# GpSimd's indirect transfers written out chunk by chunk, with each transfer's index column named directly

### What does this kernel compute?

```python
def layer0(x, weights, src, dst):              # three edge convolutions, each over a wider x
    for W, b in weights:
        xi, xj = x[dst], x[src]
        msg = relu(concat([xi, xj - xi]) @ W + b)
        agg = segment_max(msg, dst, N)
        x = concat([x, where(isfinite(agg), agg, 0)], axis=-1)
    return max(x.reshape(N, 64, 4), axis=-1)

x = layernorm(x + layer0(x, ...))
msgs = edge_weight[:, None] * x[dst]           # row = src, col = dst
agg = segment_sum(msgs, src, N)
out = agg @ weight + bias
out = out / max(norm(out), 1e-12)
return layernorm(x + out)
```

### Which lines change?

GpSimd's part of the five stages becomes plain Python loops over all 98 chunks, so every instruction is written out and every wait is for a constant. `window` and `idx_w` go, with the 125 copies and their semaphore. `index` now names the column of the whole index tile that belongs to the chunk. The `nop`s behind the waits go too. The last stage and the other engines' programs stay. `at_chunk(l, n)`, which `index` calls now, is `n` for l of 0 and 2 and `97 - n` otherwise.

```diff
--- before.py
+++ after.py
@@ -53,7 +53,6 @@
 HI = -(-N // P)
 HB = HI // 2
 NB = -(-HI // P)
-WINDOWS = -(-NCH // 4)
 Z_REP = 2
 Z_LATE = 3
 DUMMY = N + 1
@@ -162,7 +161,6 @@
         zero = sb("zero", [P, 1])
         mask = sb("mask", [P, TPC, P])
         dummy_f = sb("dummy_f", [P, 1])
-        idx_w = sb("idx_w", [P, 2, 4 * TPC], I32)
 
         work_words = 18432
         work = sb("work", [P, work_words])
@@ -339,7 +337,6 @@
         c_memset, c_zero, c_nat, c_wts, c_pool = sem("c_memset"), sem("c_zero"), sem("c_nat"), sem("c_wts"), sem("c_pool")
         c_din = sem("c_din")
         c_v, c_same, c_rows, c_out, c_tr, c_dst = sem("c_v"), sem("c_same"), sem("c_rows"), sem("c_out"), sem("c_tr"), sem("c_dst")
-        window_ready = sem("window_ready")
         x_got, x_put = [sem(f"x_got{u}") for u in range(4)], [sem(f"x_put{u}") for u in range(4)]
         h_free, h_made, h_v, h_pe, h_tr, h_pos, h_out = (sem(f"h_{t}") for t in ("free", "made", "v", "pe", "tr", "pos", "out"))
         b_in, b_out = [sem(f"b_in{u}") for u in range(4)], [sem("b_out0"), sem("b_out1")]
@@ -493,103 +490,78 @@
             gp.wait_ge(c_dst, 1)
             gp.nop(nofuse=True)
 
-            def window_chunks(n):
-
-                return min(4, NCH - n // 4 * 4) if isinstance(n, int) else 4
-
-            def window(column, l, n, k, v, use):
-
-
-                if v % 4 == 0:
-                    c = window_chunks(n)
-                    first = n if l in (0, 2) else (NCH - c) - n
-                    gp.tensor_copy(idx_w[:, v // 4, 0:c * TPC], column[:, bass.ds(first * TPC, c * TPC)]).then_inc(window_ready, 1)
-                    gp.wait_ge(window_ready, use * WINDOWS + 2 * k + v // 4 + 1)
-                    gp.nop(nofuse=True)
-
-            def index(l, n, v, j):
-
-                at = v % 4 if l in (0, 2) else window_chunks(n) - 1 - v % 4
-                return bass.IndirectOffsetOnAxis(ap=idx_w[:, v // 4, at * TPC + j:at * TPC + j + 1], axis=0)
+            def index(column, l, n, j):
+
+                at = at_chunk(l, n) * TPC + j
+                return bass.IndirectOffsetOnAxis(ap=column[:, at:at + 1], axis=0)
 
             def fetch(out_, table, rows_, done):
                 gp.indirect_dma_start(out_, None, table[:, :], rows_).then_inc(done, 16)
 
-            def gather_x(n, k8, v):
-                u, k = v % 4, 2 * k8 + v // 4
-                stored(gp, x_put[u], n, k, depth=4)
-                gp.nop(nofuse=True)
-                window(dst_g, 0, n, k8, v, 0)
+            def gather_x(n):
+                u = n % 4
+                stored(gp, x_put[u], n, n // 4, depth=4)
                 for j in range(TPC):
-                    fetch(xi[u][:, j * F:(j + 1) * F], x, index(0, n, v, j), x_got[u])
-
-            stepped(gp, [(gather_x, 0)], NCH, 8)
+                    fetch(xi[u][:, j * F:(j + 1) * F], x, index(dst_g, 0, n, j), x_got[u])
+
+            for n in range(NCH):
+                gather_x(n)
             phase_end(gp, 1)
 
 
-            def gather0(n, k8, v):
-                u = v % 4
+            def gather0(n):
+                u = n % 4
                 freed(gp, q0["t_ready"], n, depth=4)
                 freed(gp, q0["taken"], n, depth=4)
-                gp.nop(nofuse=True)
-                window(src_g, 0, n, k8, v, 1)
                 for j in range(TPC):
-                    fetch(fx3(u)[:, j, F:P + 2], xpos, index(0, n, v, j), e_got[u])
-
-            stepped(gp, [(gather0, 0)], NCH, 8)
+                    fetch(fx3(u)[:, j, F:P + 2], xpos, index(src_g, 0, n, j), e_got[u])
+
+            for n in range(NCH):
+                gather0(n)
             phase_end(gp, 2)
 
 
             for l in (1, 2):
                 s = q12[l]
 
-                def gather(n, k8, v):
-                    u = v % 4
+                def gather(n):
+                    u = n % 4
                     freed(gp, s["t_ready"], n, depth=4)
-                    gp.nop(nofuse=True)
-                    window(pos_g[l - 1], l, n, k8, v, l + 1)
                     for j in range(TPC):
-                        fetch(fx3(u)[:, j, F:P], tables[l - 1], index(l, n, v, j), e_got[u])
-
-                stepped(gp, [(gather, 0)], NCH, 8)
+                        fetch(fx3(u)[:, j, F:P], tables[l - 1], index(pos_g[l - 1], l, n, j), e_got[u])
+
+                for n in range(NCH):
+                    gather(n)
                 phase_end(gp, l + 2)
 
 
 
-            def add(m, w, j):
-                if j >= 2 or not isinstance(m, int) or m > 0:
+            def add(m, j):
+                if m > 0 or j >= 2:
                     gp.wait_ge(q3["d_add"][j % 2], 16 * (2 * m + j // 2))
-                    gp.nop(nofuse=True)
-                gp.indirect_dma_start(agg_d[j % 2][:, :], bass.IndirectOffsetOnAxis(ap=add_i[w][:, j:j + 1], axis=0),
-                                      ga[w][:, j * G:(j + 1) * G], None, compute_op=ALU.add).then_inc(q3["d_add"][j % 2], 16)
-
-            def scatter(n, k8, v):
-                u, k = v % 4, 2 * k8 + v // 4
-                z = (u - Z_LATE) % 4
-                some_y = not isinstance(n, int) or n < NCH
-                some_z = not isinstance(n, int) or n >= Z_LATE
-                if some_y:
+                gp.indirect_dma_start(agg_d[j % 2][:, :], bass.IndirectOffsetOnAxis(ap=add_i[m % 4][:, j:j + 1], axis=0),
+                                      ga[m % 4][:, j * G:(j + 1) * G], None, compute_op=ALU.add).then_inc(q3["d_add"][j % 2], 16)
+
+            def scatter(n, j):
+                u = n % 4
+                gp.indirect_dma_start(y1_d[:, :], index(dst_s, 3, n, j), yy[u][:, j * F:(j + 1) * F], None,
+                                      bounds_check=N - 1, oob_is_err=False).then_inc(q3["d_y"][u], 16)
+
+            for n in range(NCH + Z_LATE):
+                m = n - Z_LATE
+                if n < NCH:
                     gp.wait_ge(q3["y_ready"], 2 * n + 2)
-                    stored(gp, q3["d_y"][u], n, k, 64, 4)
-                    gp.nop(nofuse=True)
-                    window(dst_s, 3, n, k8, v, 4)
-                if some_z:
-                    gp.wait_ge(q3["ga_ready"], n - Z_LATE + 1)
-                    gp.wait_ge(q3["add_i"], n - Z_LATE + 1)
-                    gp.nop(nofuse=True)
+                    stored(gp, q3["d_y"][n % 4], n, n // 4, 64, 4)
+                if m >= 0:
+                    gp.wait_ge(q3["ga_ready"], m + 1)
+                    gp.wait_ge(q3["add_i"], m + 1)
                 for j in (0, 2):
-                    if some_z:
-                        add(n - Z_LATE, z, j)
-                        add(n - Z_LATE, z, j + 1)
-                    if some_y:
-                        for q in (j, j + 1):
-                            gp.indirect_dma_start(y1_d[:, :], index(3, n, v, q),
-                                                  yy[u][:, q * F:(q + 1) * F], None, bounds_check=N - 1,
-                                                  oob_is_err=False).then_inc(q3["d_y"][u], 16)
-
-            stepped(gp, [(scatter, 0)], NCH, 8)
-            for n in range(NCH, NCH + Z_LATE):
-                scatter(n, n // 8, n % 8)
+                    if m >= 0:
+                        add(m, j)
+                        add(m, j + 1)
+                    if n < NCH:
+                        scatter(n, j)
+                        scatter(n, j + 1)
             for u in range(4):
                 gp.wait_ge(q3["d_y"][u], 64 * ((NCH + 3 - u) // 4))
             for q in range(2):
```

### What did one profiled run look like?

The page is one execution under the profiler, slowest core; times in us unless marked ns, Lnnn a source line. Parts: engine busy times, 40 slices in busy tenths (PEclk is TensorE's granted clock), DMA queues, the critical chain, the costliest instruction groups (busy, mean ns, idle before and its releaser), DMA issues.

```text
span 3813.8 us, 47030 instructions
## 1 busy us (share of the span) xinstructions
PE 1874.8 (49%) x7096; PEld 994.9 (26%) x7096; DVE 2242.1 (59%) x4346; ACT 863.4 (23%) x1716; POOL 2812.5 (74%) x2590
## 2 busy tenths in 40 slices
PE   4970006777767676688788643333333333330000
PEld 1220002222223333323222333333333333330000
DVE  5980007777757777667777754444444444442996
ACT  0003205555533333311111111111111111111342
POOL 5777766777757777677777588888888888886775
PEclk9985558888778888866766555555555555555555
DMA  4629826666667877767777533333333333324995
GB/s 168 216 56 355 297 58 165 173 182 184 168 156 206 201 202 202 186 190 199 204 204 204 124 62 57 57 57 56 56 56 56 57 55 55 53 35 145 371 371 204
DMA packets 547285, 581.60 MB, mean 152 GB/s; under 512 B 332692, under 2 KB 351039, under 8 KB 547246
## 3 DMA queue, kind: packets, MB, share of 16 engines
q1 hardware_dynamic: 215530, 247.18, 22.2%
q10 hardware_dynamic: 212548, 260.06, 20.0%
q0 software_dynamic: 119168, 73.96, 15.3%
HBM read 336.87 MB, written 235.06 MB: 150 GB/s over the span
## 4 chain that ended last, share of the span: by engine, by line
POOL 34%; issue 31%; DMA 16%; PE 8%; DVE 6%; POOLq 2%; ACT 1%; SPq 1%; ACTq 0%; DVEq 0%
POOL work L516 22%; DMA agg<-work 8%; POOL agg L563 6%; POOL y_d L586 5%; DMA work<-table,idx_w 3%; PE psum L1013 1%; DMA work<-xpos,idx_w 1%; PE psum L1002 1%; DVE psum L1384 1%; DVE psum L1369 1%; PE psum L967 1%; PE psum L1014 1%; PE psum L970 1%; DMA xl<-work 1%; DMA work<-in_x_dram,idx_w 1%
## 5 line engine op out<-in xcount | busy, mean ns | idle before, releaser
L516 POOL DMA_INDIRECT work<-table,idx_w x784 | 741.1, 945 | 269.6 <-issue 225.2
L563 POOL DMA_INDIRECT agg<-work x392 | 654.7, 1670 | 138.1 <-issue 125.3
L1237 DVE TENSOR_TENSOR_SCAN work<-work,psum 64x512 f32<-64x512 f32 x485 | 606.5, 1265 | 200.5 <-PE psum L1014 139.0
L975 PE MATMUL psum<-ident,work 64*128 64x64 f32 x1960 | 246.0, 267 | 792.3 <-DVE work L1237 789.2
L586 POOL DMA_INDIRECT y_d<-work,idx_w x392 | 413.5, 1055 | 120.0 <-issue 95.3
L516 POOL DMA_INDIRECT work<-in_x_dram,idx_w x392 | 380.0, 969 | 134.9 <-issue 111.9
L975 PEld LDWEIGHTS psum<-ident,work 64*128 64x128 f32 x1960 | 186.2, 168 | 1112.5 <-issue 1112.5
L516 POOL DMA_INDIRECT work<-xpos,idx_w x392 | 370.6, 945 | 135.0 <-issue 110.3
L1341 DVE TENSOR_TENSOR work<-src_f,work 128x4 int32<-128x4 f32 x98 | 16.1, 165 | 557.3 <-DMA agg<-work 556.1
L1013 PE MATMUL psum<-work,ident 128*128 128x512 f32 (+1 forms) x392 | 285.2, 818 | 17.7 <-DVE work L1237 17.5
L959 PE MATMUL psum<-ident,work 128*128 128x128 f32 x392 | 77.7, 332 | 427.5 <-ACT work L729 326.5
(11 more groups left out here) (148 smaller groups left out, 3359.5 us busy)
## 6 DMA issues: line engine op xcount, KB each, us to landing
work<-same_d SPq DMA_DIRECT2D x392, 128.0 KB, 3.3
xl<-agg SPq DMA_DIRECT2D x96, 520.0 KB, 7.6
work<-in_x_dram ACTq DMA_DIRECT2D x72, 512.0 KB, 5.2
agg<-fill ACTq DMA_DIRECT2D x49, 520.0 KB
agg<-fill ACTq DMA_DIRECT2D x98, 260.0 KB
xpos<-work ACTq DMA_DIRECT2D x48, 528.0 KB, 4.8
part_d<-work ACTq DMA_DIRECT2D x98, 256.0 KB
table<-work ACTq DMA_DIRECT2D x196, 128.0 KB
```

Source lines behind the costliest of these rows:

```text
L516: gp.indirect_dma_start(out_, None, table[:, :], rows_).then_inc(done, 16)
L563: gp.indirect_dma_start(agg_d[j % 2][:, :], bass.IndirectOffsetOnAxis(ap=add_i[w][:, j:j + 1], axis=0), ga[w][:, j * G:(j + 1) * G], None, ...
L975: last = nc.tensor.transpose(bank[:, j * F:(j + 1) * F], rows_t[0:F, j * P:(j + 1) * P], ident[0:F, 0:F])
L1237: v.tensor_tensor_scan(back(out_[0:F, :], l), back(flags[0:F, :], l), back(data[0:F, :], l), start, ALU.add, ALU.max).then_inc(done, 1)
```

### How fast was the old version?

| | before |
|---|---|
| time, median of 3 runs | 3817.47 us (3816.94 to 3819.71) |
| the profiled execution | 3815.6 us, span 3813.8 us |
| GpSimd (POOL) busy | 2812.5 us, 74% of the span |
| VectorE (DVE) busy | 2242.1 us, 59% |
| TensorE (PE) busy | 1874.8 us, 49% |
| ScalarE (ACT) busy | 863.4 us, 23% |
| granted TensorE clock, mean | 0.644 of full speed |
| chain that ended last | POOL 34%, issue 31%, DMA 16%, PE 8%, DVE 6% |

### What was predicted before the run?

The prediction took GpSimd to bound the kernel where the change acts: 70 us from the gathering stages plus 24 from the scattering stage make 94, less 6 gives about 88, so 3,729 us, range 3,715 to 3,765.

### Did it help?

Run time went down by 2.1%.

| | before | after |
|---|---|---|
| time, median | 3817.20 us (4 runs) | 3735.58 us (3730.44 to 3737.34, 4 runs) |
| ratio to before | | 0.9787, 95% interval 0.9775 to 0.9799 |
| span of the profiled execution | 3813.8 us | 3735.5 us |

The kernel is 81.6 us faster. These are lines of the page after; L499 is now the gather, L542 the add and L547 the scatter of the fifth stage.

What follows compares the result with a forecast made beforehand.

Steps and rivals of the forecast that it cites:

- The terms for the stages: GpSimd's five stages: removing 125 copies saves 70 us in four gathering stages and about 24 us in the scattering stage, at most 94.
- the 6 us taken off for the first stage and the tails: Deducted from 94 us: first-stage gathers sometimes wait for other things, and the stages' tails belong to other engines; leaves about 88.
- the whole 0.70 us a copy: Gathering stages: after a copy the next gather starts about 1.0 us after the last ended, against 0.30 elsewhere.
- The loop costs nothing to remove: GpSimd's loops: code written out ahead of the loop has the same 0.30 us gaps as the loop's body.
- the written-out stretch: Transfers at 1,095 us, already written out ahead of the loop, with 0.30 us gaps like the loop's body at 1,154 us.
- The feared price of straight code: All 2,352 written-out transfers: fetching adds 0.05 us each, 118 us, giving about 3,841 us; chance of a slower kernel 0.04.
- The four gathering stages, 70 us: Stages one to four: 100 copies removed at 0.70 us each give 70 us.
- The statement that the transfers stay as they are: GpSimd's indirect transfers in all five stages: they remain at the same number and form.
- The fifth stage, 24 us: Scattering stage: the gap around a copy is about 1.3 us against 0.30, so 25 copies give about 24 us.
- The milder loss: Late fourth stage: TensorE's clock falls from 0.66 to 0.50, its busy time exceeds the gathers', losing some 10 to 20 us.

### Why was the prediction right in the total, and where its steps missed?

**The total.** 3,729 us were forecast, a gain of 88; 3,735.6 us were measured, a gain of 81.6 (ratio 0.9787, 0.9775 to 0.9799). Some of that closeness is luck. The terms for the stages came to 94 us and the stages gave 77.1; the 6 us taken off for the first stage and the tails cover a part of this, though the first stage gave the most of the five, 17.1 us, and the tails changed by about 1 us. The kernel was bound by GpSimd's row of indirect transfers through all five stages: the stretches from the first to the last transfer of a stage shrank by 77.1 us and the span by 78.3. The time between the transfers, copies included, fell by 101 us in those stretches, and the transfers took 24 us longer.

**The main cause.** Each of the 125 copies had a wait behind it, and behind the wait a `nop` that stands alone. That nop was most of the price. With copies, waits and nops put back but everything still written out, the kernel took 3,810.1 us, 0.9997 of the time before. With the same copies and waits and no nops it took 3,747.6 us, and in the gathering stages the idle time behind a copy was 0.27 us and not 0.77. The two ratios are 64 us apart, made up of roughly 48 us for 96 copies inside the four gathering stages, 14 us for eight gaps of 2.0 us that came only with copies and nops together, and 3 us in the fifth stage. The copies with their plain waits, which the change also removes, make up the remaining 12 to 16 us. The prediction put the whole 0.70 us a copy down to the copy and its wait and did not price the nop; the sum is the same, since the change removes all three.

The traces fit one reading. A transfer that carries its own wait can be made ready while the copy runs. A nop alone holds GpSimd's sequencer, the part that reads its instructions, until the copy has landed, and the next transfer is read and prepared only then: the nop is recorded 0.03 us after the copy's end, and the transfer starts 0.72 us after the nop. What fills the 0.72 us is not in the trace, so the preparing is argued and not shown. Behind waits that were met long ago the same nops are hidden: with nops behind all the other waits and no copies the kernel took 3,730.3 us, no more than the changed kernel. No run put back the nop behind the copy's wait alone; that it is the one that costs follows from these runs and from the place of the 0.72 us. The Trainium skill says this of the two kinds of instruction: by "Perfetto Trace Analysis", section "Sequencer Loop", an engine instruction is pushed into a queue and then waits for its semaphores, and by "PSUM — Partial Sum Buffer", section "Engine vs sequencer instructions", a nop is executed on the sequencer itself. The 0.77 us with the nop and the 0.27 us without it agree with both.

**The loop costs nothing to remove.** That was right, and the reason given for it too, that the written-out stretch had the gaps of the loop's body: written out alone, the kernel kept its time (ratio 0.9997, 0.9988 to 1.0007). The feared price of straight code did not come: the gaps stayed at 0.30 us over 2,352 transfers, all but five of those inside the stages.

**The four gathering stages, 70 us.** They gave 64.1 us. For the third stage the terms are: 24 gaps at a copy shrank by 0.68 us each, 16.3 us (the 25th copy lies ahead of the stage's first gather); two gaps of 2.0 us fell to 0.3, 3.5 us, which the prediction had not seen; and the gathers themselves took 369.6 us before and 373.2 us after, which gave 3.6 us back. The statement that the transfers stay as they are missed that last term, some 14 us over the 1,568 gathers. Its cause is open. The eight gaps of 2.0 us gave 14 us too, so two terms that were not foreseen cancel: by luck the copies' share and the measured gain are both near 64 us.

**The fifth stage, 24 us.** It gave 13.0 us. This step was wrong. I took the gap around a copy as pure loss, 1.3 us against 0.30. The gaps did shrink by 23.6 us, but the transfers between them took 10.6 us longer, mainly because the gap around a copy also moved the transfers against VectorE's scan. An add that starts under that scan takes about 2.1 us and not 1.6. There were 66 such adds before, none of them among the eight transfers behind a copy, and 86 after, spread evenly. With the scan cut to 32 of its 512 columns no add was long, and the written-out kernel's fifth stage was 26.4 us shorter than the loop kernel's, close to the 24 us that I had worked out. So the collision took the other half. The same effect shows where only the nops changed, in the two written-out kernels with copies: 88 long adds without nops, 65 with them. The idle time behind a copy of the fifth stage was 0.28 us without and 0.95 us with them, and the stage moved by just 2.9 us (1,324.2 to 1,327.1).

**TensorE.** The milder loss that I had named, that its clock falls from 0.66 to 0.50 of full speed late in the fourth stage, did not happen: from 1,850 to 2,050 us the granted clock was 0.67 after, and TensorE was busy for 179 of the 200 us; over the whole stage it was 0.68 and 418 of 485 us.

### What carries over to other kernels?

When an engine that only starts transfers sets the pace, look at what stands between a wait and the next transfer: an instruction for the sequencer alone, behind a wait that is really waited for, cost 0.50 us each time in the gathering stages here, while the same instruction behind waits already met cost nothing. Price a removed step by the gap around it only where nothing else shares the gap's timing; where another engine's instruction blocks this one, shifting the row by a microsecond can change how many transfers are hit. And where a change does three things at once (loop, copy, nop), put each back alone before it is called the cause.

### What did the runs show of the hardware that was not expected?

- **Instructions of VectorE with both tensors in SBUF hold up GpSimd's scatters and adds.** In the fifth stage the long adds, which all start under the scan, take 2.08 us before and 2.15 us after on average, all others 1.59 and 1.58; with a short scan all 392 take 1.6 us or less. What counts is the start: the 92 adds before that were already running when a scan began took 1.59 us, and so did 11 that started in its last 0.11 us. Scatters of the same stage show it too: 88 before and 89 after that start under VectorE's 0.69 us TENSOR_TENSOR with both tensors in SBUF take 1.15 and 1.17 us, and 89 and 88 that start under a TENSOR_REDUCE, with one tensor, 1.01 and 1.00. The scans of the earlier stages last 1.27 us but read one tensor from PSUM, and the 455 and 471 gathers that start under them take their usual 0.95 us. The Trainium skill, "SBUF — State Buffer", section "Who interferes with whom", says that a VectorE instruction with two SBUF inputs contends with a GpSimd instruction that reads SBUF, and that one with at most one SBUF input does not outside the modes that use two ports; these numbers agree. No run moved an operand of one scan from SBUF to PSUM, and hardly any gather starts under an instruction with two tensors in SBUF, so gathers are not settled.
- **Eight gaps of 2.0 us in the gathers** came at the same transfers with the loop and without it, but only where both the copies and the nops were there; with either left out there were none. Each is the second transfer behind a copy. What takes the 2.0 us was not found. It may be there always and hidden while GpSimd's sequencer runs ahead of the transfers; no run shows this.
- **The gathers of stages 2 to 4 took 0.945 us on average in all five kernels that make the copies, 0.954 us in the changed kernel and 0.951 us in the two other kernels without copies**, whatever tile the index came from. The undisturbed adds went the other way, 1.586 or 1.587 us with copies and 1.575 or 1.576 without. This is not explained.
